# Selective scan: dA in two PSUM banks, four scans of 512 columns a step, a quarter of the product with C on GpSimd

## What was changed

dA moves from SBUF (two buffers of 4 groups) to PSUM, two banks of one group each, which the four groups of a step take in turn. B and C have one PSUM bank each for two. The one scan over 2048 columns becomes four over 512, each of them waiting for its own exponential. ScalarE also copies C to SBUF (Cs), and GpSimd multiplies group 0 of h by it, while VectorE multiplies groups 1 to 3 by C in PSUM. The memsets of dA's first columns are gone, and the loops over states on GpSimd and ScalarE are unrolled. The initial values of the semaphores and the buffers of the output projection follow from this.

```diff
-        dA = s.sb("dA", [P, 2, CC, T])
+        Cs = s.sb("Cs", [P, 2, T])
+        e1 = s.sb("e1", [P, CC, T])[:]
         dBx = s.sb("dBx", [P, 2, CC, T])
         h = s.sb("h", [P, CC, T])
         hC = s.sb("hC", [P, 2, CC, T])
-        e1, e2 = dA[:, 0], dBx[:, 0]
-        gated = dBx[:, 1]
+        e2, gated = dBx[:, 0], dBx[:, 1]
         y_ps = [s.ps(f"y{k}", [P, T]) for k in range(CC)]
-        B_ps = [s.ps(f"B{k}", [P, T]) for k in range(2)]
-        C_ps = [s.ps(f"C{k}", [P, T]) for k in range(2)]
+        B_ps = s.ps("B", [P, T])
+        C_ps = s.ps("C", [P, T])
+        dA = [s.ps(f"dA{k}", [P, T]) for k in range(2)]
...
@@ -2415,21 +2417,27 @@
                                     ).then_inc(ready0, 1)
             with pool.Fori(0, B) as b:
 
-                pool.wait_ge(dt_ready, b + 1)
-                pool.sem_inc(passed, 1)
-                for k in range(2):
-                    last = nc.gpsimd.memset(dA[:, k, :, 0:1], 0.0)
-                last.then_inc(zero_ready, 1)
                 pool.wait_ge(dtx_ready, b + 1)
                 pool.sem_inc(passed, 1)
-                with pool.Fori(0, NS // 2) as i:
-                    for k in range(2):
-                        turn = b * NS + i * 2
-                        pool.wait_ge(B_ready, turn + (k + 1 + START))
-
-                        pool.wait_ge(scanned, turn + (k + FREE - 1))
-                        nc.gpsimd.tensor_tensor(dBx[:, k], dtx[:], Bs[:, k, :].unsqueeze(1).broadcast_to([P, CC, T]),
-                                                ALU.mult).then_inc(dBx_ready, 1)
+                def inputs(n):
+                    k = n % 2
+                    pool.wait_ge(B_ready, b * NS + (n + 1 + START))
+                    pool.wait_ge(scanned, b * (NS * CC) + (n + FREE - 1) * CC)
+                    nc.gpsimd.tensor_tensor(dBx[:, k], dtx[:], Bs[:, k, :].unsqueeze(1).broadcast_to([P, CC, T]), ALU.mult).then_inc(dBx_ready, 1)
+
+                def first_group(n):
+                    pool.wait_ge(Cs_ready, b * NS + (n + 1))
+                    pool.wait_ge(scanned, b * (NS * CC) + (n * CC + 1 + FREE * CC))
+                    pool.wait_ge(summed, b * (NS + 1) + (n + START))
+                    pool.sem_inc(passed, 1)
+                    nc.gpsimd.tensor_tensor(hC[:, n % 2, 0, :], h[:, 0, :], Cs[:, n % 2, :], ALU.mult).then_inc(hC0_ready, 1)
+
+                inputs(0)
+                inputs(1)
+                for n in range(NS):
+                    first_group(n)
+                    if n + 2 < NS:
+                        inputs(n + 2)
                 sequence_end(pool, b)
...
-                def spread_and_decay(k, n, turn):
+                def spread_row(k, turn):
                     act.wait_ge(B_spread, turn + (1 + START))
                     act.wait_ge(dBx_ready, turn + (FREE - 1))
-                    nc.scalar.activation(Bs[:, k, :], B_ps[k][:], ACT.Copy).then_inc(B_ready, 1)
-                    act.wait_ge(scanned, turn + (FREE - 1))
                     act.sem_inc(passed, 1)
-                    for m in range(CC):
-                        last = nc.scalar.activation(dA[:, k, m, 1:], dt[:, m, 1:], ACT.Exp, scale=neg_a[:, m, ds(n, 1)])
-                    last.then_inc(dA_ready, 1)
+                    nc.scalar.activation(Bs[:, k, :], B_ps[:], ACT.Copy).then_inc(B_ready, 1)
+
+                def copy_C(n, turn):
+                    act.wait_ge(C_spread, turn + (1 + START))
+                    if n >= 2:
+                        act.wait_ge(hC0_ready, turn + (START - 1))
+                    act.sem_inc(passed, 1)
+                    nc.scalar.activation(Cs[:, n % 2, :], C_ps[:], ACT.Copy).then_inc(Cs_ready, 1)
+
+                def decay(n, turn_of_m, m):
+                    act.wait_ge(scanned, turn_of_m + (m - 1 + FREE * CC))
+                    act.sem_inc(passed, 1)
+                    nc.scalar.activation(dA[m % 2][:], dt[:, m, :], ACT.Exp, scale=neg_a[:, m, ds(n, 1)]).then_inc(dA_ready, 1)
+
+                def step(k, n, turn, turn_of_m, row=True, rows=True):
+                    for m in range(2):
+                        decay(n, turn_of_m, m)
+                    if row:
+                        spread_row(1 - k, turn + 1)
+                    copy_C(n, turn)
+                    for m in range(2, CC):
+                        decay(n, turn_of_m, m)
+                    if rows:
+                        pick_rows(k, n + 2, turn)
 
                 pick_rows(0, 0, None)
                 pick_rows(1, 1, None)
+                spread_row(0, b * NS)
                 act.wait_ge(dt_ready, b + 1)
                 act.sem_inc(passed, 1)
-                with act.Fori(0, NS // 2 - 1) as i:
-                    for k in range(2):
-                        turn = b * NS + i * 2 + k
-                        spread_and_decay(k, i * 2 + k, turn)
-                        pick_rows(k, i * 2 + (k + 2), turn)
-                for k in range(2):
-                    spread_and_decay(k, NS - 2 + k, b * NS + (NS - 2 + k))
+                for n in range(NS):
+                    step(n % 2, n, b * NS + n, b * (NS * CC) + n * CC, row=(n + 1 < NS), rows=(n + 2 < NS))
                 sequence_end(act, b)
...
-                dve.wait_ge(zero_ready, b + 1)
-                dve.sem_inc(passed, 1)
-                flat = lambda v: v.rearrange("p c t -> p (c t)")
                 with dve.Fori(0, NS // 2) as i:
                     for k in range(2):
                         turn = b * NS + i * 2
-                        dve.wait_ge(dA_ready, turn + (k + 1))
+                        scans = b * (NS * CC) + i * (2 * CC)
                         dve.wait_ge(dBx_ready, turn + (k + FREE + 1))
                         dve.wait_ge(hC_ready, turn + (k + START))
-                        nc.vector.tensor_tensor_scan(flat(h[:]), flat(dA[:, k]), flat(dBx[:, k]), 0.0, ALU.mult, ALU.add
-                                                     ).then_inc(scanned, 1)
-                        dve.wait_ge(scanned, turn + (k + 1 + FREE))
+                        dve.wait_ge(hC0_ready, turn + (k + START))
+                        dve.sem_inc(passed, 1)
+                        for m in range(CC):
+                            dve.wait_ge(dA_ready, scans + (k * CC + m + 1))
+                            nc.vector.tensor_tensor_scan(h[:, m, :], dA[m % 2][:], dBx[:, k, m, :], 0.0, ALU.mult, ALU.add
+                                                         ).then_inc(scanned, 1)
+                        dve.wait_ge(scanned, scans + (k * CC + CC + FREE * CC))
                         dve.wait_ge(C_spread, turn + (k + 1 + START))
 
                         dve.wait_ge(summed, b * (NS + 1) + i * 2 + (k + START))
-                        nc.vector.tensor_tensor(hC[:, k], h[:], C_ps[k][:].unsqueeze(1).broadcast_to([P, CC, T]), ALU.mult
+                        nc.vector.tensor_tensor(hC[:, k, 1:], h[:, 1:], C_ps[:].unsqueeze(1).broadcast_to([P, CC - 1, T]), ALU.mult
                                                 ).then_inc(hC_ready, 1)
...
-                    nc.tensor.matmul(dst[k][:], picked[:, k, e, :], parts[:], start=True, stop=True).then_inc(sem, 1)
+                    nc.tensor.matmul(dst[:], picked[:, k, e, :], parts[:], start=True, stop=True).then_inc(sem, 1)
...
-                pe.wait_ge(B_ready, b * NS + START)
-                pe.wait_ge(hC_ready, b * NS + START)
+                pe.wait_ge(B_ready, b * NS + (1 + START))
                 spread(0, 1, b * NS + 1)
-                spread(1, 1, b * NS + 1)
-                pe.wait_ge(B_ready, b * NS + (1 + START))
+                pe.wait_ge(B_ready, b * NS + (2 + START))
                 spread(0, 0, b * NS + 2)
 
                 def step(turn, k, last):
 
                     pe.wait_ge(hC_ready, turn + START)
-                    spread(1, 1 - k, turn + 1)
+                    pe.wait_ge(Cs_ready, turn)
+                    spread(1, k, turn)
+                    pe.wait_ge(hC0_ready, turn + START)
+                    add_up(1 - k, False)
                     if not last:
-                        pe.wait_ge(B_ready, turn + (1 + START))
+                        pe.wait_ge(B_ready, turn + (2 + START))
                         spread(0, k, turn + 2)
-                    add_up(1 - k, False)
 
                 with pe.Fori(0, NS // 2 - 2) as i:
                     for k in (1, 0):
                         step(b * NS + i * 2 + (2 - k), k, False)
                 step(b * NS + (NS - 3), 1, False)
                 step(b * NS + (NS - 2), 0, True)
-                end = b * NS + (NS - 2)
-                for k in range(2):
-                    pe.wait_ge(hC_ready, end + (k + 1 + START))
-                    add_up(k, False)
+                step(b * NS + (NS - 1), 1, True)
+                pe.wait_ge(hC_ready, b * NS + (NS + START))
+                pe.wait_ge(hC0_ready, b * NS + (NS + START))
+                add_up(1, False)
```

## What the kernel has to compute

```python
dbc = xc @ W_xp
dtr, Bs, Cs = jnp.split(dbc, [DT_RANK, DT_RANK + N], axis=-1)
dt = jax.nn.softplus(dtr @ W_dt + b_dt)
A = -jnp.exp(A_log)
dA = jnp.exp(dt[..., None] * A)
dBx = (dt * xc)[..., None] * Bs[:, :, None, :]
def step(h, inp):
    dA_t, dBx_t, C_t = inp
    h = dA_t * h + dBx_t
    y = jnp.einsum('bdn,bn->bd', h, C_t)
    return (h, y)
```

## Where the time went without the edit

| what | before |
|---|---|
| time, median of 3 runs (lowest to highest) | 5837.71 us (5835.8 to 5841.47) |
| profiled execution: time, span | 5844.57 us, 5842.8 us |
| VectorE, scan of 2048 columns (L2557) | 64 times, 407.7 us, mean 6371 ns |
| VectorE idle before these scans | 26.5 us, of it 20.2 us until dBx was ready |
| GpSimd, dBx (L2431) | 64 times, 290.3 us, mean 4538 ns |
| TensorE, adding hC into y (L2610) | 544 times, 314.8 us, mean 733 ns |
| ScalarE, exponentials of dA (L2487) | 256 times, 163.6 us; idle before them 241.2 us, until a scan had ended |

### Profiler output for the unedited kernel

One profiled execution on the slowest core, in us unless ns is written; L12 is line 12 of the kernel. 1 busy time (PEld: TensorE's weight loads), 2 busy tenths in 40 slices (PEclk: granted clock), 3 DMA queues, 4 the chain that ended last, 5 costly groups with the idle time before them and its releaser, 6 DMA issues. The chain is left out here.

```text
span 5842.8 us, 88606 instructions
## 1 busy us (share of the span) xinstructions
PE 5037.7 (86%) x37226; PEld 2878.5 (49%) x37226; DVE 3160.2 (54%) x5622; ACT 2194.6 (38%) x3487; POOL 985.7 (17%) x604
## 2 busy tenths in 40 slices
PE   6889996999999999998999946555627999999897
PEld 3478874666666666665444422222213333333365
DVE  5667763555555555553000067977855666666360
ACT  5734433444444444442111143444312444444421
POOL 0155542110110110000000023423431000000021
PEclk9999998999999999998999978787868999999898
DMA  2311101000000000001000000000001000000122
GB/s 83 130 61 53 47 32 42 6 9 26 6 9 26 6 9 20 6 6 81 0 0 0 0 27 0 0 0 0 0 5 37 1 12 1 12 1 1 53 76 100
DMA packets 45366, 143.96 MB, mean 25 GB/s; under 512 B 6928, under 2 KB 18768, under 8 KB 38240
## 3 DMA queue, kind: packets, MB, share of 16 engines
q1 hardware_dynamic: 43472, 134.55, 6.5%
q0 software_dynamic: 1536, 4.20, 0.2%
HBM read 102.69 MB, written 36.04 MB: 24 GB/s over the span
## 5 line engine op out<-in xcount | busy, mean ns | idle before, releaser
L1471 DVE CUSTOM_DVE_ANT_0 ma_prob<-ma_ring,ma_mask 128x400 f32<-128x400 f32 (+1 forms) x1024 | 527.4, 572 | 260.2 <-PE ma_ring L1575 260.2
L1913 DVE TENSOR_REDUCE fa_part<-fa_ring 128x1 f32<-128x512 f32 x768 | 490.4, 685 | 231.9 <-PE fa_ring L2047 159.8
L1869 ACT ACTIVATE fa_prob<-fa_ring 128x512 f32<-128x512 f32 (+1 forms) x832 | 441.0, 600 | 449.8 <-PE fa_ring L2047 365.7
L2027 PE MATMUL fa_ring<-fa_K,fa_Q 32*128 32x512 f32 (+1 forms) x2048 | 540.9, 546 | 2.1
L1484 DVE COPY ma_PT<-ma_ring 128x512 f32<-128x512 f32 x512 | 341.8, 688 | 287.4 <-PE ma_ring L1585 287.0
L2047 PE MATMUL fa_ring<-fa_Qm,fa_K 32*128 32x512 f32 (+1 forms) x1664 | 472.5, 634 | 0.8 <-DVE fa_Qm L1930 0.8
L1585 PE MATMUL ma_ring<-ident,ma_prob 128*128 128x128 f32 (+1 forms) x3328 | 462.1, 280 | 6.7 <-ACT ma_prob L1430 6.7
L1599 PE MATMUL ma_pv<-ma_PT,ma_V 128*64 128x256 f32 (+1 forms) x3328 | 457.8, 393 | 0.0
L2238 PE MATMUL ffn_mid<-ffn_hid,ffn_h 128*128 128x512 f32 x1024 | 441.5, 593 | 9.7 <-DVE ffn_hid L2204 6.3
L1585 PEld LDWEIGHTS ma_ring<-ident,ma_prob 128*128 128x128 f32 (+1 forms) x3328 | 357.0, 141 | 163.6 <-issue 105.1
L2557 DVE TENSOR_TENSOR_SCAN scan_h<-scan_dA,scan_dBx 128x2048 f32<-128x2048 f32 x64 | 407.7, 6371 | 26.5 <-POOL scan_dBx L2431 20.2
(11 more groups left out here) (379 smaller groups left out, 7784.0 us busy)
## 6 DMA issues: line engine op xcount, KB each, us to landing
gd_rows<-gp_tile SPq DMA_DIRECT2D x16, 1024.0 KB, 4.2
gd_c_vg<-gd_rows SPq DMA_DIRECT2D x16, 1024.0 KB
moe_w<-in_moe_w SPq DMA_DIRECT2D x16, 1024.0 KB, 7.1
ma_w<-in_ma_w SPq DMA_DIRECT2D x32, 384.0 KB, 3.1
gd_rows<-gp_gate SPq DMA_DIRECT2D x16, 512.0 KB, 5.1
gd_c_qk<-gd_rows SPq DMA_DIRECT2D x16, 512.0 KB
ffn_h<-in_ffn_h SPq DMA_DIRECT2D x2, 4096.0 KB, 22.7
ma_ctxT<-in_ctxT SPq DMA_DIRECT2D x4, 1601.0 KB, 6.7
```

Of the source, the lines that this page charges most:

```text
L1471: nc.vector.tensor_tensor_reduce(prob[:, u % 2, t, h, k0:k0 + width], bank("S", u, t, n, h)[:, 0:width], mask[:, b % 2, half * 2 + t, k0:k ...
L1869: nc.scalar.activation(prob[0:n, (u * KT + kt) % PROBS, j, :], bank("scores", u, kt, j)[0:n, :], ACT.Exp, scale=SCALE).then_inc(p_ready, 1)
L1913: ins = nc.vector.tensor_reduce(part[:, t, j, n:n + 1], src[:], AX, ALU.max)
L2027: last = nc.tensor.matmul(bank("chunk", u, i)[:, at * w:(at + 1) * w], Q[rows, b % 2, g, tile * P:(tile + 1) * P], K[rows, b % 2, g, k0:k0 ...
```

## Measured

New time over old: 0.9764, so faster.

The kernel after takes 5702.61 us (median of 4 runs, 5697.34 to 5706.56) where the kernel before took 5839.59 us (5835.8 to 5845.94) on the same chip: a ratio of 0.9764, 95% interval 0.9747 to 0.9781, or 137 us less. (The table of the profile before has three of these four runs.) The profiled executions have spans of 5699.6 and 5842.8 us.

What follows compares the result with a forecast made beforehand. VectorE was taken to bound the scan's steps: 1.5 us off the scans and 0.5 off the product, less 0.2 for starts and 0.1 for stalls, gave 1.7 us a step, 109 us over 64 steps: 5729 us, range 5700 to 5770.

Steps and rivals of the forecast that it cites:

- The scan stands still while GpSimd works: VectorE's scan, both inputs in SBUF: 1.95 us beside GpSimd cost 1.81; with dA in PSUM it should run free.
- Three groups instead of four on VectorE: VectorE's product of h with C: about 1.75 us for 2.29, 0.5 us less a step.
- Four scans take 4 x 1.22 us: VectorE's scans: 4.9 us where the mean was 6.37, 1.5 less a step; 0.2 added for three more starts.
- 0.1 us a step of stalls: Allowance for stalls in each step of the scan, 0.1 us set against the saving.
- The exponentials, the copy of C and GpSimd fit, and TensorE comes close: Paths beside VectorE: GpSimd 5.7 us and TensorE 6.8 us in a step of some 7.2; neither binds.
- The way to the other side: Scans with dA in PSUM still held up: step 10.5 to 12 us, kernel about 5990 us; slower had chance 0.06.

## Review

### Why the prediction held, and which of its terms was off

The kernel was forecast to take 5729 us, 109 us less than before, within 5700 to 5770. It took 5702.6 us, 137 us less: the mechanism held, and the time came out 26 us under the forecast, only 3 us inside the range.

The main cause of the 137 us is that VectorE's scans are no longer held up by GpSimd. With dA put back into SBUF and all else as after, the kernel took 5984.7 us for 5702.6, and the scans alone were busy for 281.3 us more. With GpSimd's product cut to half in the kernel before, so that it ended beside VectorE's product with C, the scan fell from 6.37 to 4.53 us in the mean, 118 us over 64 steps, and the kernel from 5843 to 5715 us. Of the scans' 407.7 us before, 64 times the fastest of 4.42 us makes 283 us, so some 125 us were holds; the split into four gave 9 of them back. The quarter of the product given to GpSimd is worth another 34 us, and 16 us more of waiting on VectorE come off.

- The scan stands still while GpSimd works, the product with C in PSUM does not, so dA in PSUM frees the scan: right. After, 256 scans took 1195 to 1225 ns with GpSimd at work beside most of them. The Trainium skill, SBUF — State Buffer, section "SBUF: two separate sides", states the rule: a pair of ports is shared, and a VectorE operation with two SBUF inputs and a GpSimd operation that reads SBUF lock each other out for a whole instruction. The traces agree: with dA in SBUF the first scan of a step waited until GpSimd's 4.51 us were over, and GpSimd's small product took 1.92 us for 1.27 when a scan was under way.
- Three groups instead of four on VectorE save 0.5 us a step: right. The product fell from 2.29 to 1.75 us, 34.1 us in all, and with it wholly on VectorE the kernel took 5742.3 us.
- Four scans take 4 x 1.22 us, of which 0.16 us is fixed in each, and 0.2 us for three more starts, 5.1 us: this is the term that was mis-sized. They took 4.57 us in the timeline. The three more starts were counted twice, once in the 0.16 us and once in the 0.2 us, together up to 0.67 us a step. By the records the fixed part is smaller (1197 ns for 512 columns and 4424 ns for 2048 leave 0.12 us), and the records of 1.20 us follow each other at 1.12 us, so they lie partly over each other. With the scan split into four and nothing else changed, the kernel before took 10 us more, 0.15 us a step. The term was 0.5 us a step too dear, 33 us in all.
- 0.1 us a step of stalls: too small. VectorE's idle time ahead of scans and products rose by 15.7 us, 0.25 us a step, with 16.5 us of waits for its own last product ahead of the scans. That is 0.15 us a step more than forecast and takes 9 us of the 33 back, and 5729 - 33 + 9 = 5705 is near the 5702.6 us measured.
- The exponentials, the copy of C and GpSimd fit, and TensorE comes close with 6.8 us in a step of 7.2: they fit, and TensorE had more room than said. It was busy for 36.5 of the 50 us from 3469 to 3519, at a granted clock of 0.86, and for 30.9 of the next 50 us, at 1.00, and it waited 128.2 us in all for VectorE's product ahead of the spreads of C. Leaving the copy of C out, with the quarter, took only 1.9 us off VectorE's idle time ahead of the scans.
- The way to the other side, scans that are held up by GpSimd even with dA in PSUM, was priced at 5990 us. It did not come about. The kernel with dA in SBUF, where the scans were held up in fact, took 5984.7 us: the place of this one tile decides between 2.4% less and 2.4% more.

### What to carry to other kernels

Where the same VectorE instruction comes in several durations, look at what GpSimd does beside the long ones: here 1.95 us of overlap went with 1.81 us of excess. Moving one of its two SBUF inputs to PSUM, or halving GpSimd's work so that all of it ran beside an instruction that has an input in PSUM, took the cost away. Moving more work to GpSimd pays only once that is done: with dA in SBUF, the quarter took 0.53 us a step off VectorE and held up a scan for 1.04 us. Where the instruction on GpSimd starts counts as well: in the same kernel dBx started 1.09 us after VectorE's product instead of together with it, its time beside that product fell from 128 to 28 us, and the kernel was 2.4% slower than before. And a row's duration is not its price in a series: take the distance between the starts of neighbours.

### What the runs showed of the hardware beyond that

- GpSimd's 512-column product took 1.25 to 1.30 us beside scans with one input in PSUM, and 1.63 to 1.93 us beside scans with both in SBUF. The hold works both ways, and in the steps read here the instruction that waited was the one that came second. A half dBx that started 0.38 us into a scan with both inputs in SBUF took 6.22 us for 2.37.
- GpSimd's whole dBx product took 4.49 to 4.56 us in every kernel that has it, scans held or not: in the steps read here it began ahead of the scans that it held.
- A free scan costs the same from either place: at the fastest 1191 ns for 512 columns with both inputs in SBUF and 1195 ns with dA in PSUM. In a row of four it is 4.57 us with dA in PSUM, against 4.42 us for one scan of 2048 columns in SBUF and 0.15 us for the split alone in SBUF.
